# One sum of the preceding group beside each pair of scores, in the third and fourth layers' attention

## The chip, the core and the metric

The kernel runs on one core of one Trainium2 chip. The metric is the time of one execution of the whole program in microseconds on the device, as the median of several runs. An execution is one launch; everything from the inputs to the output of four layers is in it.

## The reference, cut to what matters

The program computes four layers on 3125 nodes with 256 features and 50000 edges that are sorted by their destination. Each layer is a graph step with a residual and then a network of experts with a residual. The third graph step (L2) and the fourth (L3) are attention over edges. For L3 the reference says:

```python
qkv = x @ Wqkv + bqkv
q, k, v = ...                                  # 16 heads of 8, 8 and 16 features
qe = q[s] * SCALE + (edge_attr @ Wq_rpe + bq_rpe)
ke = k[t] + (edge_attr @ Wk_rpe + bk_rpe)
compat = jnp.einsum('ehd,ehd->eh', qe, ke)     # one score for each edge and head
attn = _segment_softmax(compat, s, n)          # softmax over the edges of a node
msg = (v[t] * attn[..., None]).reshape(e, DIM)
out = jax.ops.segment_sum(msg, s, num_segments=n)
```

L2 does the same with 4 heads of 64 features; there the score is a product of key, query and a row for the edge's relation, one of 64, and its sums go by the edges' destinations.

## The kernel before, in words

The function `tile_attention` makes one such step. Its work comes in tiles of 128 edges, 16 tiles to a group, 26 groups for each of the two layers. In the trace the third layer's names begin with L2g_edges and the fourth's with L3g_edges. One iteration n of its loop does the scores of group n and the sums of group n - 1; two sets of buffers take turns. What each engine does in it:

- GpSimd gathers for each tile the 128 rows of the edges' other ends from HBM, into `other` (line 1667). Every fourth gather waits until the sum of the tile that lay in its place is done: the first four wait for sum 3 of the group that used the buffer last, the next for sum 7, then 11 and 15. (Sums are numbered 0 to 15 within a group.)
- SyncE loads flags, links and the places of the edges (`hot_t`, `kinds`, `record`). It waits for looks and for the tops of the scores.
- TensorE looks up, for a pair of tiles, the rows of the edges' own ends with one-hot matmuls (`look_unit`, lines 1801 and 1804 in L3, 1811 to 1813 in L2). It works two pairs ahead of VectorE, into two PSUM buffers that take turns. Between the looks it makes the sums of the preceding group (`sums`, line 1832): one matmul with a tile's one-hot as weights, into one of two PSUM banks in L2 and of three in L3. The matmul for sum k waits until the sum two (or three) before it was added. In the trace one such sum is two records.
- VectorE multiplies, for each of the eight pairs, the gathered rows by the looked-up ones (`key_of`, line 1965 or 1964), by the query (`times_query`, line 1971), and reduces to scores a pair later (line 1975). Between them it adds finished sums into the result that it holds in SBUF (`add`, line 2003); each add waits for its sum and for the add before it. In L3 it also weights the values of the preceding group (`weigh_pair`, line 2017).
- ScalarE takes exponentials, weights the values of the group in L2 (line 1767) and builds the one-hots of the preceding group's tiles (line 1724); the first half of the next build waits for sum 7.

After the eighth pair comes the part that this text calls the tail. TensorE waits for the last score, and turns the scores (line 1871), VectorE runs two scans over the edges to find each node's largest score (lines 2090 and 2095), TensorE brings the ends of the rows to one line (line 1887, in L3 1882), VectorE scans that line (2107 to 2121), TensorE carries the result back (1901, in L3 1896), VectorE takes the tops (2136, 2142), TensorE turns them back (1909), and VectorE takes the difference of score and top (2149), the last one of the group's steps. Into these steps are set sums 8 and 9, behind the turn, 10 and 11, behind the ends, and 12 to 15, behind the carry, and the adds for them.

The order on each engine is the order in which the code is written. Of the lines below, `size` is 16 and `pairs` and `tail` are 8; `additive` is the first layer's kind, which the function serves too.

Of the kernel before, what the change touches and what calls it, by code (L numbers as in the profile page):

```python
# [139 lines left out]
class Program:  # L140
# [1418 lines left out]
    def tile_attention(self, name, e, kind, heads, dim, table, acc, lookup, size, extra=None):  # L1559
# [11 lines left out]
        additive, attributes = kind == "additive", kind == "attributes"  # L1571
# [8 lines left out]
        tail = 8  # L1580
        pairs = size // 2
        units = 1 if additive else pairs
        ahead = 2
# [5 lines left out]
        with stack:  # L1589
# [182 lines left out]
            def _(pe):  # L1772
# [74 lines left out]
                def group(i, h, n, warm, last):  # L1847
                    had = warm or h > 0
                    past, past_h = n - 1, 1 - h
# [4 lines left out]
                    else:  # L1854
# [5 lines left out]
                        for u in range(pairs):  # L1860
                            if had and 2 * u < size - tail:
                                sums(past, past_h, (2 * u, 2 * u + 1))
                            on = u + ahead
                            if on < pairs:
                                if on % 4 == 0:
                                    block_of = blocks_of(n, 2 * on)
                                look_unit(n, h, on, had, block_of)
                    pe.wait_ge(scored, n + 1)
                    pe.sem_inc(passed, 1)
# [6 lines left out]
                    if had:  # L1876
                        sums(past, past_h, range(size - tail, size - tail + 2))
                    pe.wait_ge(chosen if attributes else scanned, n + 1)
# [41 lines left out]
            def _(dve):  # L1920
# [122 lines left out]
                def score_pairs(i, h, n, had):  # L2043
# [3 lines left out]
                    for u in range(pairs):  # L2047
                        key_made = key_of(i, h, n, u)
                        if had and 1 <= u <= 4:
                            add(past, 2 * u - 2, block_of)  # L2050
                        if had and attributes:
                            weigh_pair(past, 1 - h, u)
                        if u > 0:
                            reduced[u - 1] = own.fire(sum_by_head(n, u - 1))
                        times_query(u, key_made)
                        if had and 1 <= u <= 4:
                            add(past, 2 * u - 1, block_of)
                    dve.wait_ge(flags_in[h], 16 * flag_dmas * (i + 1))
                    if had:
                        mark_last(h)  # L2060
                    own.since(reduced[pairs - 2])
                    sum_by_head(n, pairs - 1).then_inc(scored, 1)

                def mark_last(h):
# [1655 lines left out]
```

## Time and profile before

| | |
|---|---|
| median of 3 runs | 6780.05 us (6776.12 to 6780.55) |
| profiled execution | 6780.17 us, its span 6778.5 us |
| mean granted TensorE clock | 0.777 of full speed |
| TensorE matmul busy | 4177.7 us (62%) |
| VectorE busy | 3476.5 us (51%) |
| GpSimd busy | 3166.3 us (47%) |
| ScalarE busy | 1796.1 us (26%) |

Busy shares are means over all the layers. The change touches two stretches of 771 and 731 us, so the rows below are of these stretches alone. In all views PE is TensorE (PEld its weight loads), DVE VectorE, ACT ScalarE, POOL GpSimd and SP SyncE. A granted clock of 1.00 is 2.4 GHz, 0.50 is 1.2 GHz, and what lies between them is a mean over a stretch that had both. A row with `xN` groups N records.

### The profile page before, as it was taken

The page shows a single profiled execution, that of the slowest core. Times are in us where ns is not written, and L with a number is a line of the kernel's source. Part 1 is how long each engine was busy: PE and PEld are TensorE (multiplying, and loading weights), DVE is VectorE, ACT ScalarE, POOL GpSimd, SP SyncE. Part 2 cuts the span into 40 slices and gives each one's busy share as a digit, 9 for nine tenths or more (in the row PEclk, how much of TensorE's full clock was granted, in tenths as well). Part 3 has the DMA queues.
Part 4 walks back from the last instruction along what each step waited for, and adds up shares of the span by engine and source line. Part 5 has one row for each costly group of instructions (what it writes and reads, how often), then busy time and mean ns, then how long its engine had stood idle before and what let it go on. Part 6 is the DMA issues. An engine that isn't in the chain of part 4 may idle for free. (4 is left out here: it accounts for less than half of the span.)

```text
span 6778.5 us, 73150 instructions
## 1 busy us (share of the span) xinstructions
PE 4177.7 (62%) x19320; PEld 3158.0 (47%) x19320; DVE 3476.5 (51%) x9078; ACT 1796.1 (26%) x5509; POOL 3166.3 (47%) x2990
## 2 busy tenths in 40 slices
PE   3444366617727764444984788863199806888865
PEld 3344244416614433443763455533188703666554
DVE  7685266631134444464223788864211125888833
ACT  2120255502200002111111677761122201232211
POOL 0382477525447760574760445420477323555400
PEclk9999677758956556566997778776599958999877
DMA  2212344305623330111112656530266534555400
GB/s 76 84 63 69 100 129 130 87 21 169 186 74 103 103 90 4 18 20 29 25 17 82 179 171 190 171 118 19 68 191 201 158 77 117 147 144 145 113 11 25
DMA packets 438985, 664.87 MB, mean 98 GB/s; under 512 B 177069, under 2 KB 310418, under 8 KB 436295
## 3 DMA queue, kind: packets, MB, share of 16 engines
q0 software_dynamic: 153952, 354.45, 20.0%
q1 hardware_dynamic: 263834, 287.63, 13.4%
q10 hardware_dynamic: 20800, 18.09, 0.9%
q8 instruction: 173, 2.83, 0.2%
q14 instruction: 226, 1.85, 0.1%
HBM read 598.14 MB, written 61.67 MB: 97 GB/s over the span
## 5 line engine op out<-in xcount | busy, mean ns | idle before, releaser
L1667 POOL DMA_INDIRECT L2g_edges_other<-L2g_table,L2g_edges_picks x416 | 396.4, 953 | 558.7 <-PE L2g_edges_sum_ps L1832 227.8
L1667 POOL DMA_INDIRECT L3g_edges_other<-L3g_table,L3g_edges_picks x416 | 426.9, 1026 | 434.9 <-PE L3g_edges_sum_ps L1832 173.0
L1667 POOL DMA_INDIRECT L0g_edges_other<-L0g_other,L0g_edges_picks x416 | 429.6, 1033 | 237.8 <-issue 114.6
L1488 PE MATMUL L1g_edges_sum_ps<-L1g_edges_other,L1g_edges_hot 128*125 128x257 f32 x832 | 390.1, 621 | 187.5 <-DMA L1g_edges_other<-L1g_rows,L1g_edges_picks 107.3
L1464 POOL DMA_INDIRECT L1g_edges_other<-L1g_rows,L1g_edges_picks x416 | 406.0, 976 | 195.8 <-issue 111.5
L1767 ACT ACTIVATE L2g_edges_other<-L2g_edges_other 128x64 f32<-128x64 f32 x1664 | 402.3, 333 | 0.1
L875 POOL DMA_INDIRECT L1f_gat_edges_other<-L1f_gat_other,L1f_gat_edges_record x256 | 257.0, 1004 | 309.6 <-DMA L1f_gat_edges_record<-gate_records 228.8
L1488 PEld LDWEIGHTS L1g_edges_sum_ps<-L1g_edges_other,L1g_edges_hot 128*125 128x125 f32 x832 | 222.9, 295 | 354.5 <-DMA L1g_edges_other<-L1g_rows,L1g_edges_picks 205.5
L1832 PE MATMUL L2g_edges_sum_ps<-L2g_edges_other,L2g_edges_hot 128*125 128x260 f32 x832 | 339.3, 540 | 12.3 <-ACT L2g_edges_other L1767 6.6
L1522 DVE TENSOR_TENSOR L1g_sums<-L1g_sums,L1g_edges_sum_ps 125x257 f32 x416 | 176.0, 423 | 299.1 <-PE L1g_edges_sum_ps L1488 290.1
L1832 PE MATMUL L0g_edges_sum_ps<-L0g_edges_other,L0g_edges_hot 128*125 128x264 f32 x832 | 292.8, 496 | 55.6 <-DVE all_XT L2003 38.1
L1767 ACT ACTIVATE L0g_edges_other<-L0g_edges_other 128x64 f32<-128x64 f32 x1248 | 299.2, 333 | 0.1
L1832 PE MATMUL L3g_edges_sum_ps<-L3g_edges_other,L3g_edges_hot 128*125 128x272 f32 x832 | 274.5, 459 | 37.4 <-DVE all_XT L2003 24.6
L1801 PE MATMUL L3g_edges_look_ps<-L3g_rpe,L3g_edges_attr_t 128*128 128x256 f32 x832 | 280.5, 420 | 23.4 <-DVE L3g_edges_product L1971 22.3
L576 POOL DMA_INDIRECT src_records<-L1f_experts_src_record,L1f_experts_src_place x204 | 259.2, 1271 | 74.8 <-issue 74.5
L547 POOL DMA_INDIRECT gate_records<-place_src_gate_pairs,place_src_gate_place x176 | 236.1, 1341 | 61.2 <-issue 57.9
L576 POOL DMA_INDIRECT src_records<-experts_tiles_src_record,_experts_tiles_src_place x196 | 231.9, 1183 | 59.7 <-issue 59.1
L1832 PEld LDWEIGHTS L0g_edges_sum_ps<-L0g_edges_other,L0g_edges_hot 128*125 128x125 f32 x832 | 176.0, 234 | 149.9 <-DVE all_XT L2003 110.3
L2003 DVE TENSOR_TENSOR all_XT<-all_XT,L0g_edges_sum_ps 125x264 f32 x416 | 178.5, 429 | 128.0 <-PE L0g_edges_sum_ps L1832 92.9
L3037 PE MATMUL L2f_experts_tiles_up<-L2f_experts_tiles_xt,L2f_experts_tiles_w1s 128*128 128x256 f32 x1088 | 242.0, 381 | 2.4 <-DVEq L3132 1.2
L3049 PE MATMUL L2f_experts_tiles_down<-L2f_experts_tiles_w2s,L2f_experts_tiles_hid 128*128 128x256 f32 x1088 | 241.5, 380 | 0.0
L1811 PE MATMUL L2g_edges_look_ps<-all_X,L2g_edges_hot_t 125*128 x832 | 177.2, 296 | 92.4 <-DVE L2g_edges_kinds L1954 59.4
(911 smaller groups left out, 10262.8 us busy)
## 6 DMA issues: line engine op xcount, KB each, us to landing
L2f_experts_tiles_w1s<-in_L_ffn_W SPq DMA_DIRECT2D x34, 1024.0 KB
L2f_experts_tiles_w2s<-in_L_ffn_W SPq DMA_DIRECT2D x34, 1024.0 KB
L0f_experts_tiles_w1s<-in_L_ffn_W SPq DMA_DIRECT2D x34, 512.0 KB
L0f_experts_tiles_w2s<-in_L_ffn_W SPq DMA_DIRECT2D x34, 512.0 KB, 4.3
L2g_edges_kinds<-to_dst_types SPq DMA_DIRECT2D x26, 512.0 KB
L0g_edges_hot_t<-to_dst_local_rows SPq DMA_DIRECT2D x13, 1000.0 KB
L2g_edges_hot_t<-to_dst_local_rows SPq DMA_DIRECT2D x26, 500.0 KB
L3g_edges_hot_t<-to_src_local_rows SPq DMA_DIRECT2D x26, 500.0 KB
```

The lines of the kernel that those rows point to most:

```text
L547: pool.indirect_dma_start(self.gate_records, bass.IndirectOffsetOnAxis(ap=place[:, c:c + 1], axis=0), pairs[:, c, :], None).then_inc(self. ...
L576: pool.indirect_dma_start(self.src_records, bass.IndirectOffsetOnAxis(ap=place[:, c:c + 1], axis=0), record[:, c, :], None).then_inc(self. ...
L875: pool.indirect_dma_start(other[h][:, k, :], None, other_table, bass.IndirectOffsetOnAxis(ap=other_index[h](k), axis=0)).then_inc(gathered ...
L1464: pool.indirect_dma_start(other[h][:, k, 0:width], None, table, bass.IndirectOffsetOnAxis(ap=picks[h][:, k:k + 1], axis=0)).then_inc(gathe ...
L1488: nc.tensor.matmul(sum_ps[k % 4][:], hot[h][:, k, :], other[h][:, k, :], start=True, stop=True)\
L1667: pool.indirect_dma_start(other[h][:, k, 0:rows_w], None, table, bass.IndirectOffsetOnAxis(ap=picks[h][:, k:k + 1], axis=0)).then_inc(gath ...
L1767: nc.scalar.activation(other[h][:, k, at_j], other[h][:, k, at_j], ACT.Copy, scale=other[h][:, k, width + j:width + j + 1]).then_inc(weigh ...
L1801: nc.tensor.matmul(to[:, j, :], attr_t[h][:, k // 4, :], extra[:, k % 4, :], start=True, stop=False)
L1832: nc.tensor.matmul(sum_ps[k % banks][:], hot[:, k, :], other[h][:, k, 0:cell], start=True, stop=True).then_inc(summed, 1)
L2003: tt(here, here, sum_ps[k % banks][:].unsqueeze(1), ALU.add).then_inc(added, 1)
L3037: ins = nc.tensor.matmul(up[m % 4][:, 0:SLOTS], w1s[h][:, c, 128 * m:128 * (m + 1)], xt[h][:, c, :], start=(c == 0), stop=(c == KC - 1))
L3049: ins = nc.tensor.matmul(down[k][:, 0:D], hid[h][:, m, 128 * k:128 * (k + 1)], w2s[h][:, m, :], start=(m == 0), stop=(m == hc - 1))
```

## The change

In the third and fourth layers each of the eight pairs of the loop now has one sum on TensorE: sum u stands ahead of the look two pairs on. Before, the first four pairs had two each. A ninth sum, sum 8, follows at the loop's end, ahead of the wait for the last score; only sum 9 is left behind the turn. On VectorE pairs 1 to 7 have one add each, between the key product and the reduce; before, pairs 1 to 4 had two, one there and one behind the query product. The eighth add follows the last reduce, ahead of the build of the next one-hot, and the ninth stays where it was, between the two scans in L2 and behind them in L3. The first layer keeps its order. The lines of the changed file are one more from line 1582 on, and three more behind TensorE's loop.

```diff
@@ -1579,6 +1579,7 @@
         links_n = 2 * size
         tail = 8
         pairs = size // 2
+        while_turned = 1 if additive else 2
         units = 1 if additive else pairs
         ahead = 2
         rows_ring = 1 if additive else 2
@@ -1858,13 +1859,15 @@
                                 block_of = blocks_of(n, 2 * u)
                             look_unit(n, h, u, had, block_of)
                         for u in range(pairs):
-                            if had and 2 * u < size - tail:
-                                sums(past, past_h, (2 * u, 2 * u + 1))
+                            if had:
+                                sums(past, past_h, (u,))
                             on = u + ahead
                             if on < pairs:
                                 if on % 4 == 0:
                                     block_of = blocks_of(n, 2 * on)
                                 look_unit(n, h, on, had, block_of)
+                        if had:
+                            sums(past, past_h, (pairs,))
                     pe.wait_ge(scored, n + 1)
                     pe.sem_inc(passed, 1)
                     for b in range(sets):
@@ -1874,7 +1877,7 @@
                     if attributes and not last:
                         turn_attributes(i + h, 1 - h)
                     if had:
-                        sums(past, past_h, range(size - tail, size - tail + 2))
+                        sums(past, past_h, range(size - tail + while_turned - 1, size - tail + 2))
                     pe.wait_ge(chosen if attributes else scanned, n + 1)
                     pe.sem_inc(passed, 1)
                     if attributes:
@@ -2046,20 +2049,20 @@
                         block_of = blocks_of(past, 0)
                     for u in range(pairs):
                         key_made = key_of(i, h, n, u)
-                        if had and 1 <= u <= 4:
-                            add(past, 2 * u - 2, block_of)
+                        if had and u > 0:
+                            add(past, u - 1, block_of)
                         if had and attributes:
                             weigh_pair(past, 1 - h, u)
                         if u > 0:
                             reduced[u - 1] = own.fire(sum_by_head(n, u - 1))
                         times_query(u, key_made)
-                        if had and 1 <= u <= 4:
-                            add(past, 2 * u - 1, block_of)
                     dve.wait_ge(flags_in[h], 16 * flag_dmas * (i + 1))
                     if had:
                         mark_last(h)
                     own.since(reduced[pairs - 2])
                     sum_by_head(n, pairs - 1).then_inc(scored, 1)
+                    if had:
+                        add(past, pairs - 1, block_of)
 
                 def mark_last(h):
                     own.fire(ts(at_last[:], self.places[0:lanes, :], joins[h][:, 1:2], None, ALU.is_equal))
```

TensorE in L2, from the last matmuls of the eighth pair's look to the turning back, before. In these rows `look_ps` is the looked-up pair, `sum_ps` a sum and `turn_ps` the room of the turns:

```order
L1811 MATMUL L2g_edges_look_ps<-L2g_piece,L2g_edges_hot_t 128x256
L1812 MATMUL L2g_edges_look_ps<-L2g_relations,L2g_edges_kinds 128x64
L1813 MATMUL L2g_edges_look_ps<-L2g_relations,L2g_edges_kinds 128x64
L1871 MATMUL L2g_edges_turn_ps<-all_ident,L2g_edges_score 64x128
L1832 MATMUL L2g_edges_sum_ps<-L2g_edges_other,L2g_edges_hot 125x260 x2
L1887 MATMUL L2g_edges_turn_ps<-all_ident,L2g_edges_most 1x64 x2
L1832 MATMUL L2g_edges_sum_ps<-L2g_edges_other,L2g_edges_hot 125x260 x2
L1901 MATMUL L2g_edges_turn_ps<-L2g_edges_ones,L2g_edges_line_most 64x1 x2
L1832 MATMUL L2g_edges_sum_ps<-L2g_edges_other,L2g_edges_hot 125x260 x4
L1909 MATMUL L2g_edges_turn_ps<-all_ident,L2g_edges_top 128x64
```

And now:

```order
L1812 MATMUL L2g_edges_look_ps<-L2g_piece,L2g_edges_hot_t 128x256
L1813 MATMUL L2g_edges_look_ps<-L2g_relations,L2g_edges_kinds 128x64
L1814 MATMUL L2g_edges_look_ps<-L2g_relations,L2g_edges_kinds 128x64
L1833 MATMUL L2g_edges_sum_ps<-L2g_edges_other,L2g_edges_hot 125x260 x3
L1874 MATMUL L2g_edges_turn_ps<-all_ident,L2g_edges_score 64x128
L1833 MATMUL L2g_edges_sum_ps<-L2g_edges_other,L2g_edges_hot 125x260
L1890 MATMUL L2g_edges_turn_ps<-all_ident,L2g_edges_most 1x64 x2
L1833 MATMUL L2g_edges_sum_ps<-L2g_edges_other,L2g_edges_hot 125x260 x2
L1904 MATMUL L2g_edges_turn_ps<-L2g_edges_ones,L2g_edges_line_most 64x1 x2
L1833 MATMUL L2g_edges_sum_ps<-L2g_edges_other,L2g_edges_hot 125x260 x4
L1912 MATMUL L2g_edges_turn_ps<-all_ident,L2g_edges_top 128x64
```

Three sums (6, 7 and 8) come behind the last look and ahead of the turn, where there were none, and one is behind it where there were two.

VectorE in L2, from the eighth pair's key product to the build of the next one-hot, before (`product` from `other` is the key product, `all_XT` with `sum_ps` an add, an ISA row the setting of its address, `hot_t` the build):

```order
L1965 TENSOR_TENSOR L2g_edges_product<-L2g_edges_other,L2g_edges_look_ps 128x512
L1975 TENSOR_REDUCE L2g_edges_score<-L2g_edges_product 128x2x4
L1971 TENSOR_TENSOR L2g_edges_product<-L2g_edges_product,L2g_edges_look_ps 128x512
L2065 TENSOR_SCALAR L2g_edges_at_last<-all_places,L2g_edges_joins 1x125
L2066 TENSOR_SCALAR L2g_edges_not_last<-all_places,L2g_edges_joins 1x125
L1975 TENSOR_REDUCE L2g_edges_score<-L2g_edges_product 128x2x4
L1994 TENSOR_LOAD tiles_to_dst_blocks
L1950 TENSOR_SCALAR L2g_edges_hot_t<-L2g_edges_hot_t,all_lane 125x2048
```

And now:

```order
L1968 TENSOR_TENSOR L2g_edges_product<-L2g_edges_other,L2g_edges_look_ps 128x512
L2006 ISA
L2006 TENSOR_TENSOR all_XT<-all_XT,L2g_edges_sum_ps 125x260
L1978 TENSOR_REDUCE L2g_edges_score<-L2g_edges_product 128x2x4
L1974 TENSOR_TENSOR L2g_edges_product<-L2g_edges_product,L2g_edges_look_ps 128x512
L2068 TENSOR_SCALAR L2g_edges_at_last<-all_places,L2g_edges_joins 1x125
L2069 TENSOR_SCALAR L2g_edges_not_last<-all_places,L2g_edges_joins 1x125
L1978 TENSOR_REDUCE L2g_edges_score<-L2g_edges_product 128x2x4
L2006 ISA
L2006 TENSOR_TENSOR all_XT<-all_XT,L2g_edges_sum_ps 125x260
L1997 TENSOR_LOAD tiles_to_dst_blocks
L1953 TENSOR_SCALAR L2g_edges_hot_t<-L2g_edges_hot_t,all_lane 125x2048
```

The eighth pair got an add between its key product and the reduce, and a second one comes behind the last reduce. What follows the build, an add between the scans among it, is the same.

TensorE in L3, the same place as the first, before (`attr_ps` is the turning of the next edges' features):

```order
L1804 MATMUL L3g_edges_look_ps<-all_XH,L3g_edges_hot_t 128x128
L1871 MATMUL L3g_edges_turn_ps<-all_ident,L3g_edges_score 128x128 x2
L1839 MATMUL L3g_edges_attr_ps<-all_ident,L3g_edges_record 128x128 x4
L1832 MATMUL L3g_edges_sum_ps<-L3g_edges_other,L3g_edges_hot 125x272 x2
L1882 MATMUL L3g_edges_turn_ps<-L3g_edges_spread,L3g_edges_head_of 16x32 x2
L1832 MATMUL L3g_edges_sum_ps<-L3g_edges_other,L3g_edges_hot 125x272 x2
L1896 MATMUL L3g_edges_turn_ps<-L3g_edges_line_most,L3g_edges_row_of_head 128x32 x2
L1832 MATMUL L3g_edges_sum_ps<-L3g_edges_other,L3g_edges_hot 125x272 x4
L1909 MATMUL L3g_edges_turn_ps<-all_ident,L3g_edges_top 128x128 x2
```

And now:

```order
L1805 MATMUL L3g_edges_look_ps<-all_XH,L3g_edges_hot_t 128x128
L1833 MATMUL L3g_edges_sum_ps<-L3g_edges_other,L3g_edges_hot 125x272 x3
L1874 MATMUL L3g_edges_turn_ps<-all_ident,L3g_edges_score 128x128 x2
L1840 MATMUL L3g_edges_attr_ps<-all_ident,L3g_edges_record 128x128 x4
L1833 MATMUL L3g_edges_sum_ps<-L3g_edges_other,L3g_edges_hot 125x272
L1885 MATMUL L3g_edges_turn_ps<-L3g_edges_spread,L3g_edges_head_of 16x32 x2
L1833 MATMUL L3g_edges_sum_ps<-L3g_edges_other,L3g_edges_hot 125x272 x2
L1899 MATMUL L3g_edges_turn_ps<-L3g_edges_line_most,L3g_edges_row_of_head 128x32 x2
L1833 MATMUL L3g_edges_sum_ps<-L3g_edges_other,L3g_edges_hot 125x272 x4
L1912 MATMUL L3g_edges_turn_ps<-all_ident,L3g_edges_top 128x128 x2
```

Here too three sums moved ahead of the turn, of which one came from behind it and two from earlier in the loop.

## Rows read from the trace of the kernel before

**Rows 1.** Both attention stretches: start:end, us, busy us (xcount) by engine, PEclk, DMA share, GB/s.
```profile
3767.00:4538.00 771.00, 635.61 (x3166) 389.70 (x3163) 647.97 (x1462) 581.04 (x2182) 365.75 (x384) 0.80 0.57 167
5714.00:6445.00 731.00, 601.70 (x3313) 439.65 (x3311) 643.25 (x1820) 212.68 (x572) 396.35 (x384) 0.91 0.52 136
```

**Rows 2.** Tile view of the last difference: duration ns min/median/max, first and last start.
```profile
L2149 DVE TENSOR_TENSOR L2g_edges_args<-L2g_edges_score,L2g_edges_turn_ps x26: 212/214/221, 3762.8 to 4517.9; 128x64 f32<-128x64 f32 x26
...
L2149 DVE TENSOR_TENSOR L3g_edges_args<-L3g_edges_score,L3g_edges_turn_ps x26: 412/414/420, 5709.3 to 6427.5; 128x256 f32<-128x256 f32 x26
```

**Rows 3.** VectorE's waits in L2g: us in total, times, longest us.
```profile
DVE all_XT L2003 <- PE L2g_edges_sum_ps L1832: 67.4, 134, 4.4
...
DVE L2g_edges_product L1965 <- DMA L2g_edges_other<-L2g_table,L2g_edges_picks: 5.6, 5, 2.1
```

**Rows 4.** VectorE's waits in L3g.
```profile
DVE all_XT L2003 <- PE L3g_edges_sum_ps L1832: 26.5, 89, 1.0
DVE all_XT L2003 <- DVE all_XT L2003: 17.2, 85, 0.6
```

**Rows 5.** TensorE's waits, L2g and L3g.
```profile
PE L2g_edges_turn_ps L1871 <- DVE L2g_edges_score L1975: 86.4, 25, 5.4
...
PE L3g_edges_turn_ps L1871 <- DVE L3g_edges_score L1975: 64.2, 25, 2.6
```

**Rows 6.** VectorE timeline, L2g: start us, us, what, [idle before <-releaser].
```profile
4144.30 0.69 DVE L1965 TENSOR_TENSOR L2g_edges_product<-L2g_edges_other,L2g_edges_look_ps 128x512 f32<-128x512 f32 x1 [0.76 <-DMA L2g_edges_other<-L2g_table,L2g_edges_picks]
...
4150.58 0.43 DVE L2003 TENSOR_TENSOR all_XT<-all_XT,L2g_edges_sum_ps 125x260 f32 x1 [0.65 <-PE L2g_edges_sum_ps L1832]
```

**Rows 7.** VectorE timeline, L3g.
```profile
6058.66 0.44 DVE L2003 TENSOR_TENSOR all_XT<-all_XT,L3g_edges_sum_ps 125x272 f32 x1 [0.32 <-PE L3g_edges_sum_ps L1832]
...
6077.51 0.44 DVE L2003 TENSOR_TENSOR all_XT<-all_XT,L3g_edges_sum_ps 125x272 f32 x1 [0.47 <-PE L3g_edges_sum_ps L1832]
...
6084.95 0.41 DVE L2149 TENSOR_TENSOR L3g_edges_args<-L3g_edges_score,L3g_edges_turn_ps 128x256 f32<-128x256 f32 x1
...
6113.07 0.41 DVE L2149 TENSOR_TENSOR L3g_edges_args<-L3g_edges_score,L3g_edges_turn_ps 128x256 f32<-128x256 f32 x1
```

**Rows 8.** TensorE timeline, L3g pair loop.
```profile
6057.82 1.15 PE L1832 MATMUL L3g_edges_sum_ps<-L3g_edges_other,L3g_edges_hot 128*125 128x272 f32 x4 [0.62 <-DVE L3g_edges_other L2017]
...
6060.07 1.13 PE L1832 MATMUL L3g_edges_sum_ps<-L3g_edges_other,L3g_edges_hot 128*125 128x272 f32 x4
6061.04 0.59 PE L1801 MATMUL L3g_edges_look_ps<-L3g_rpe,L3g_edges_attr_t 128*128 128x256 f32 x2
```

**Rows 9.** Stretches around two turns of L2g, columns as in rows 1.
```profile
4145.00:4149.00 4.00, 0.03 (x1) 0.00 (x0) 4.00 (x9) 4.00 (x17) 0.66 (x1) 0.94 0.65 222
...
4154.00:4158.50 4.50, 4.50 (x14) 2.62 (x13) 2.79 (x9) 0.20 (x1) 2.85 (x3) 0.50 0.32 85
...
3824.50:3831.00 6.50, 6.50 (x29) 3.94 (x29) 3.72 (x8) 6.50 (x29) 3.81 (x4) 0.50 0.80 215
```

**Rows 10.** TensorE timeline, L2g: two sums at either clock.
```profile
4138.86 1.19 PE L1832 MATMUL L2g_edges_sum_ps<-L2g_edges_other,L2g_edges_hot 128*125 128x260 f32 x4
...
4149.27 2.03 PE L1832 MATMUL L2g_edges_sum_ps<-L2g_edges_other,L2g_edges_hot 128*125 128x260 f32 x4
```

**Rows 11.** VectorE timeline, L2g: starts of the last difference of five groups.
```profile
3794.56 0.21 DVE L2149 TENSOR_TENSOR L2g_edges_args<-L2g_edges_score,L2g_edges_turn_ps 128x64 f32<-128x64 f32 x1
...
3823.90 0.21 DVE L2149 TENSOR_TENSOR L2g_edges_args<-L2g_edges_score,L2g_edges_turn_ps 128x64 f32<-128x64 f32 x1
...
3855.82 0.22 DVE L2149 TENSOR_TENSOR L2g_edges_args<-L2g_edges_score,L2g_edges_turn_ps 128x64 f32<-128x64 f32 x1
...
4100.60 0.21 DVE L2149 TENSOR_TENSOR L2g_edges_args<-L2g_edges_score,L2g_edges_turn_ps 128x64 f32<-128x64 f32 x1
...
4128.83 0.21 DVE L2149 TENSOR_TENSOR L2g_edges_args<-L2g_edges_score,L2g_edges_turn_ps 128x64 f32<-128x64 f32 x1
```

**Rows 12.** GpSimd timeline, L2g: the first gather behind the eleventh and twelfth sum.
```profile
4154.87 0.95 POOL L1667 DMA_INDIRECT L2g_edges_other<-L2g_table,L2g_edges_picks  x1 [9.21 <-PE L2g_edges_sum_ps L1832]
```

## The prediction

> **What bounds the kernel now.** I read the stretches' table first [rows 1]. In the third layer's attention (L2g, 771 us) VectorE is busy 648 us and TensorE 636; in the fourth layer's (L3g, 731 us) 643 and 602. Neither engine is full: they hand work to each other. The clock column is the second thing to see: TensorE got 0.80 of its full speed in L2g and 0.91 in L3g. The tile view gives the period of a group, from the first and last start of its last difference [rows 2]: (4517.9 - 3762.8)/25 = 30.2 us in L2g and (6427.5 - 5709.3)/25 = 28.73 us in L3g. A change worth 0.1 us a group is 2.5 us a stage.
>
> The waits by engine come next. In L2g VectorE waits 67.4 us for the sums [rows 3], in L3g 26.5 us [rows 4]. TensorE's largest wait is for the last score, before it turns the scores: 86.4/25 = 3.5 us a group in L2g, 64.2/25 = 2.6 in L3g [rows 5]. So VectorE sets the pace in the pair loop, while TensorE stands at the loop's end; behind the turn TensorE has eight sums left and VectorE waits for them. The change moves one of those eight, and spreads the other sums, into that stand.
>
> **The change part by part.** No operation is added or dropped: 16 sums and 16 adds a group as before. Ahead of the turn now stand nine sums, not eight; ahead of the last score seven adds, not eight (the eighth right behind it, the ninth where it was).
>
> A, L2g, the ninth sum is done before the turn. Its add waits 0.65 us between the two scans [rows 6]; nothing else is late there, since the sum was issued before the group's adds reached it, and all behind it on VectorE starts that much earlier. TensorE's ends, carries and sums 10 to 15 start earlier by the same, having one sum less in front. 25 x 0.65 = -16 us. Bounds: 0, if a later wait takes it up, and -25 x 0.65.
>
> B, L2g, key products come earlier. The seventh pair's key product needs the last four gathered tiles. Before it VectorE now does five adds, not eight. An add holds it about 0.34 us (4150.58 to the next start [rows 6] bounds it: 0.43 us at most), so that key product comes 1.0 us earlier, measured from the group's start. Its gathers start with sum 15 of the preceding group, which moves with the group. In five groups this key product already waits for the gathers, 5.6 us in all [rows 3], 0.76 in one [rows 6]. Where it waits, the 1.0 us is lost again (the work moved behind it is not hidden, only done later). Bounds: 0 and 25 x 1.0 = +25. Five of 25 wait now and some more must be within 1 us of it; I take 8 of 25, +8 us.
>
> C, L3g, the ninth and tenth sums. In about half of the groups their adds wait, the tenth 0.47 us in the one shown [rows 7], of which 0.2 us would go to the preceding add in any case (17.2 us in 85 waits [rows 4]). With one sum of the two gone from behind the turn both waits go: about 0.5 x 25 groups x 2 adds x 0.27 = -7 us. Bounds 0 and, by the row of totals [rows 4], -26.5.
>
> D, L3g, the pair loop. There an add stood 0.32 us for its sum even where only one pair of sums preceded it [rows 7]. Now a sum stands between every two looks. The chain that TensorE and VectorE make is: query product, the look two pairs on, a sum, its add, weighting, reduce, query product. By the starts of consecutive blocks [rows 8] two sums take 6061.04 - 6060.07 = 0.97 us, so one 0.49, and a pair's look 6060.07 - 6057.82 - 0.97 = 1.28. The first add began 6058.66 - 6057.82 = 0.84 us after its sum. I estimate 0.33 us for each of VectorE's small operations here (the row's 0.44 less what the next one overlaps) and 0.60 for the weighting. Look 1.28, sum to add 0.84, add, weighting, reduce and query product 1.6, a semaphore 0.2: 3.92 us for two pairs, against VectorE's own work, twice (4 x 0.33 + 0.60) = 3.84. It builds up by 0.08 us every second pair from the second on, two or three times, and a part is hidden where TensorE waited for the query product before: +0.12 x 25 = +3 us. Bounds: 0, and seven adds that each wait 0.32, 25 x 7 x 0.32 = +56, which the chain above makes improbable.
>
> E, the clock. This is the largest term and the least known. The windows of one L2g group show the clock at 0.94 while TensorE stood (0.03 us busy of 4.0), then 0.50 with TensorE full, to the end of the tail; in another group it is still 0.50 at 3824.5 to 3831, over the next group's first looks [rows 9]. A pair of sums takes 2.03 us at that level, 1.19 at the other [rows 10]. The place of the low stretch decides its price. From the starts of the last difference [rows 11]: 28.2 us for a group whose clock came back within the tail (4100.60 to 4128.83), 29.3 where the tail alone was low (3794.56 to 3823.90), 31.9 where the first looks were low as well (3823.90 to 3855.82). Of the 25 such periods eight are over 31.7. Now three sums of 0.6 us, 1.8 in all, stand in or near that stand. They cut it to pieces. In L2g the ninth sum waits for the seventh add (two banks), which VectorE gives in the eighth pair, so the last piece is about 1.4 us by my count of what VectorE still has to do; in L3g, with three banks, 1.6 to 1.8 us. In the row group the clock fell only when the stand was over. So with a shorter stand I expect it to fall still, but 1 to 2 us later, and as the tail has one sum less at its start, the low stretch lies further towards the next group's first looks, where it costs 31.9 - 29.3 = 2.6 us a group. I take five more of the 25 groups, 5 x 2.6 = +13 us. In L3g the fast group is 28.12 (6084.95 to 6113.07 [rows 7]) and the mean 28.73, so the clock costs 0.6 a group now; I take as much again, +15. Bounds: all groups at the fast rows' period, 25 x (28.2 - 30.2) + 25 x (28.1 - 28.73) = -66; all L2g groups as the worst, 25 x (31.9 - 30.2) = +43, and L3g doubled, +15: +58.
>
> The Trainium skill weighs in here, page "TensorE: Matmul & The Clock Gate", section "What's actually happening": it says that "the default state is throttled, and activity releases the throttle". The trace agrees that the clock falls behind the one long stand of a group. By that rule taken alone, filling the stand would keep the clock up and speed the kernel; that is the first rival below.
>
> F, at nothing: sum 3 comes about 2.4 us later and sum 7 at the loop's end, so the eight gathers that wait for them on the GpSimd queue start later. Its cover is that queue's own stand, 9.21 us ahead of the gather at 4154.87 [rows 12]; moved gathers fill it, 5 us for four. Without that cover each microsecond would come out at B's key product. The build of the one-hot on ScalarE waits for sum 7 too; ScalarE's next product is needed only a group later. The SyncE loads wait for looks and tops alone, and do not move.
>
> Sum: -16 + 8 - 7 + 3 + 13 + 15 = +16 us. On the profiled execution's 6780.17 us this is 6796; the median of the runs, 6780.05, is the same within 0.2 us. So **6796 us**, with 6785 to 6812 as the likeliest case's own range.
>
> **The rivals.** First, the other side: the clock stays up through the tail, since TensorE's longest stand falls from 3.5 us to 1.4. Price: every L2g group as the 28.2 row and every L3g group as the 28.1 row, in which A and C are contained, -66 us: 6714; half of the groups, 6747. With E's costs gone the small terms stand at -12, so from the second group kept up it can be told as faster. For it: the fall follows the stand. Against: the stand does not vanish, the matmuls in the pair loop leave TensorE partly idle, and the sum that would have followed the turn is gone from the tail.
>
> Second, E is nothing and the small terms remain: -16 + 8 - 7 + 3 = -12, 6768 us. It is also the case in which waits removed are met by the tail's other waits. For it: the clock's stretches already scatter from group to group.
>
> Third, the gathers bind in every L2g group: B is +25 instead of +8, 6813 us. For it: the waits of five groups. Against: only five.
>
> **How the numbers follow.** What can be told from no change is 0.2%, 13.6 us. The forecast has 0.40, the clock kept up 0.20, the cancelling 0.25, the binding gathers 0.15. Slower by over 0.2%: three quarters of the first and all of the last, 0.45. Faster: the second, and a fifth of the third, 0.25. Within: 0.30. The range cuts half of the clock rival and the far end of the gathers: 6748 to 6826.
>
> **What would show it.** A: no wait of the add between the two scans. B: the key products' wait for gathers, 5.6 us before, at 10 to 20. C: the sum waits in L3g below 20. E: the granted clock of the two stretches at or under 0.80 and 0.91, and more first key products that wait over 1 us for looks. The periods should be near 30.3 and 29.1. If both clocks rise by 0.03 or more, the forecast has the wrong sign and the first rival holds; if neither clock nor periods move, the second.

## The result, and the profile after

The changed kernel takes 6825.41 us (median of 6, 6810.87 to 6842.12) against 6779.57 us of the kernel before beside it (6768.98 to 6783.65). The ratio is 1.0072, with a 95% interval from 1.0054 to 1.0090: slower by 0.7%, 46 us where +16 was forecast. Its profiled execution has a span of 6825.5 us and a mean granted clock of 0.771.

The two stretches of the changed kernel, with the columns of [rows 1]:

```profile
3770.00:4546.00 776.00, 669.02 (x3167) 386.41 (x3165) 648.34 (x1462) 582.20 (x2184) 383.95 (x384) 0.79 0.59 166
...
5728.00:6495.00 767.00, 655.76 (x3313) 456.94 (x3312) 649.18 (x1823) 209.90 (x573) 386.77 (x384) 0.86 0.50 130
```

VectorE's busy time is what it was. TensorE is busy 669 and 656 us where it was 636 and 602, with the same matmuls, and its clock fell from 0.80 to 0.79 and from 0.91 to 0.86. The last differences of the groups, which answer to [rows 2]:

```profile
L2152 DVE TENSOR_TENSOR L2g_edges_args<-L2g_edges_score,L2g_edges_turn_ps x26: 212/214/220, 3766.3 to 4526.1; 128x64 f32<-128x64 f32 x26
...
L2152 DVE TENSOR_TENSOR L3g_edges_args<-L3g_edges_score,L3g_edges_turn_ps x26: 412/414/421, 5723.6 to 6474.9; 128x256 f32<-128x256 f32 x26
```

L2g has a period of (4526.1 - 3766.3)/25 = 30.39 us, before 30.20: +5 us over 25 groups. L3g has (6474.9 - 5723.6)/25 = 30.05, before 28.73: +33 us. Of the 47 us between the two spans the other 9 lie outside these 50 periods: 3.5 ahead of the first one of L2g and 6.1 between the two layers' periods. VectorE's waits in L2g [rows 3], then in L3g [rows 4]:

```profile
DVE all_XT L2006 <- PE L2g_edges_sum_ps L1833: 65.0, 133, 4.4
DVE L2g_edges_product L1968 <- PE L2g_edges_look_ps L1814: 34.4, 43, 1.5
...
DVE L2g_edges_product L1968 <- DMA L2g_edges_other<-L2g_table,L2g_edges_picks: 4.5, 7, 0.9
```

```profile
DVE L3g_edges_product L1967 <- PE L3g_edges_look_ps L1805: 50.1, 38, 2.3
DVE all_XT L2006 <- PE L3g_edges_sum_ps L1833: 23.3, 77, 0.8
...
DVE all_XT L2167 <- PE L3g_edges_factor_ps L1918: 8.4, 18, 0.5
```

In L3g the key product now waits 50.1 us for looks, before 13.1. TensorE's waits for VectorE in L2g and L3g [rows 5]:

```profile
PE L2g_edges_turn_ps L1874 <- DVE L2g_edges_score L1978: 38.8, 25, 1.6
...
PE L2g_edges_turn_ps L1890 <- DVE L2g_edges_most L2098: 19.5, 25, 1.0
...
PE L3g_edges_turn_ps L1874 <- DVE L3g_edges_score L1978: 46.3, 25, 1.9
PE L3g_edges_turn_ps L1885 <- DVE L3g_edges_spread L2102: 31.5, 25, 1.6
PE L3g_edges_turn_ps L1899 <- DVE L3g_edges_line_most L2118: 10.1, 20, 0.8
```

The stand ahead of the turn shrank from 3.5 to 1.55 us a group in L2g and from 2.6 to 1.85 in L3g. (A stand is time in which TensorE waits for another engine.) Behind the turn are new ones. The longest is ahead of the ends: 31.5/25 = 1.26 us in L3g and 0.8 in L2g. Before, it was 0.2 us in L2g, and in L3g almost none:

```profile
PE L3g_edges_turn_ps L1882 <- DVE L3g_edges_spread L2099: 1.3, 4, 0.6
```

One L3g group on TensorE's timeline, from the turn (L1874) to the next looks (L1802), shows where they are:

```profile
5989.53 0.41 PE L1874 MATMUL L3g_edges_turn_ps<-all_ident,L3g_edges_score 128*128 128x128 f32 x2 [1.85 <-DVE L3g_edges_score L1978]
...
5990.22 0.62 PE L1833 MATMUL L3g_edges_sum_ps<-L3g_edges_other,L3g_edges_hot 128*125 128x272 f32 x2
5992.07 0.28 PE L1885 MATMUL L3g_edges_turn_ps<-L3g_edges_spread,L3g_edges_head_of 128*16 128x32 f32 x4 [1.23 <-DVE L3g_edges_spread L2102]
...
5993.94 1.01 PE L1899 MATMUL L3g_edges_turn_ps<-L3g_edges_line_most,L3g_edges_row_of_head 16*128 16x32 f32 x4 [0.48 <-DVE L3g_edges_line_most L2118]
5994.89 3.99 PE L1833 MATMUL L3g_edges_sum_ps<-L3g_edges_other,L3g_edges_hot 128*125 128x272 f32 x8
...
6000.18 1.22 PE L1802 MATMUL L3g_edges_look_ps<-L3g_rpe,L3g_edges_attr_t 128*128 128x256 f32 x2
```

And the granted clock of the same group, in windows with the columns of [rows 9]:

```profile
5985.00:5989.50 4.50, 2.68 (x16) 1.79 (x15) 4.47 (x13) 2.24 (x8) 2.59 (x4) 1.00 0.40 119
5989.50:5993.80 4.30, 2.70 (x16) 1.76 (x16) 3.94 (x13) 1.70 (x3) 2.92 (x3) 1.00 0.53 144
5993.80:5999.20 5.40, 5.26 (x14) 3.83 (x14) 4.17 (x15) 0.51 (x2) 3.83 (x4) 0.52 0.50 142
5999.20:6005.00 5.80, 5.80 (x26) 4.49 (x26) 2.48 (x7) 3.97 (x11) 3.81 (x4) 0.57 0.68 160
```

Up to 5993.8 the clock is 1.00, though TensorE works only 2.7 of each 4.3 to 4.5 us there. In the third window it falls, just ahead of TensorE's longest unbroken piece of the tail, eight records of sums in 3.99 us, and it stays low over the first looks (1.22 us where such a block takes 0.65 to 0.70). In the kernel before the low stretch lay elsewhere. In this L3g group of it the two sums behind the ends are slow (1.66 us, against 1.13 [rows 8]), and the first looks are fast again:

```profile
5987.70 0.41 PE L1871 MATMUL L3g_edges_turn_ps<-all_ident,L3g_edges_score 128*128 128x128 f32 x2 [2.57 <-DVE L3g_edges_score L1975]
...
5990.72 1.66 PE L1832 MATMUL L3g_edges_sum_ps<-L3g_edges_other,L3g_edges_hot 128*125 128x272 f32 x4
...
5996.83 0.70 PE L1801 MATMUL L3g_edges_look_ps<-L3g_rpe,L3g_edges_attr_t 128*128 128x256 f32 x2
```

In the changed kernel VectorE pays for the slow looks, from the last difference to the next key product:

```profile
5999.38 0.41 DVE L2152 TENSOR_TENSOR L3g_edges_args<-L3g_edges_score,L3g_edges_turn_ps 128x256 f32<-128x256 f32 x1
...
6003.11 0.42 DVE L1967 TENSOR_TENSOR L3g_edges_product<-L3g_edges_other,L3g_edges_look_ps 128x256 f32<-128x256 f32 x1 [2.32 <-PE L3g_edges_look_ps L1805]
```

It waits 2.32 us where 0.75 is the usual. In 17 of the 25 L3g groups that wait is between 2.25 and 2.9 us, with periods of 30.3 to 31.7. They come in rows, eleven groups and then six; the other eight have 28.1 to 29.2. The group from 6090.8 to 6118.9, one of 28.1, has the same stands behind the turn, and the clock stays up in its tail (the carry takes 0.60 us, not 1.01):

```profile
6111.87 0.28 PE L1885 MATMUL L3g_edges_turn_ps<-L3g_edges_spread,L3g_edges_head_of 128*16 128x32 f32 x4 [1.23 <-DVE L3g_edges_spread L2102]
...
6113.74 0.60 PE L1899 MATMUL L3g_edges_turn_ps<-L3g_edges_line_most,L3g_edges_row_of_head 16*128 16x32 f32 x4 [0.48 <-DVE L3g_edges_line_most L2118]
```

So the stands alone do not decide whether the clock falls. In L2g the first looks are slow in 14 of 25 groups, before in eight.

### The profile page after: what moved, and what is told of

It reads as the page before. It is cut to its first block and busy times, and to the rows that moved or that the text cites. A ratio compares the mean times of both kernels' runs of the same rounds, so it can differ in the third digit from the quotient of the medians.

```text
span 6825.5 us, 73150 instructions
## 1 busy us (share of the span) xinstructions
PE 4273.6 (63%) x19320; PEld 3175.9 (47%) x19320; DVE 3481.9 (51%) x9078; ACT 1793.9 (26%) x5509; POOL 3169.3 (46%) x2990
## 3 DMA queue, kind: packets, MB, share of 16 engines
q14 instruction: 226, 1.85, 0.1%
## 5 line engine op out<-in xcount | busy, mean ns | idle before, releaser
L1802 PE MATMUL L3g_edges_look_ps<-L3g_rpe,L3g_edges_attr_t 128*128 128x256 f32 x832 | 303.1, 449 | 9.4 <-DVE L3g_edges_product L1974 5.7
L1833 PE MATMUL L3g_edges_sum_ps<-L3g_edges_other,L3g_edges_hot 128*125 128x272 f32 x832 | 296.0, 477 | 11.1 <-DVE all_XT L2006 6.3
```

The costliest lines, as they stand in the source:

```text
L1802: nc.tensor.matmul(to[:, j, :], attr_t[h][:, k // 4, :], extra[:, k % 4, :], start=True, stop=False)
L1833: nc.tensor.matmul(sum_ps[k % banks][:], hot[:, k, :], other[h][:, k, 0:cell], start=True, stop=True).then_inc(summed, 1)
```

## The experiments

Theory 1: one sum less behind the turn leaves TensorE standing in the tail; the clock falls in mid-tail and takes the last sums and the next group's first looks with it. Theory 2: the new order in the pair loop, one sum, one look, one add, costs by its hand-offs. Each kernel was timed beside the kernel before.

| kernel | us | before | ratio (95%) |
|---|---|---|---|
| ninth sum back behind the turn | 6788.42 | 6778.41 | 1.0014 (1.0003 to 1.0026) |
| ninth sum moved, loop as before | 6814.41 | 6778.41 | 1.0054 (1.0041 to 1.0067) |
| change in the fourth layer alone | 6806.99 | 6778.41 | 1.0044 (1.0032 to 1.0057) |
| change in the third layer alone | 6791.62 | 6778.41 | 1.0021 (1.0011 to 1.0031) |
| changed, idle matmuls both sides of the turn | 6770.47 | 6771.69 | 0.9988 (0.9975 to 1.0001) |
| changed, idle matmuls ahead alone | 6789.36 | 6771.69 | 1.0015 (1.0003 to 1.0028) |
| changed, idle matmuls behind alone | 6753.98 | 6771.69 | 0.9966 (0.9953 to 0.9979) |
| before, idle matmuls ahead | 6753.15 | 6771.69 | 0.9971 (0.9958 to 0.9983) |
| changed, idle matmuls through the tail | 6754.10 | 6776.19 | 0.9965 (0.9951 to 0.9978) |
| before, idle matmuls ahead and in the tail | 6733.58 | 6776.19 | 0.9938 (0.9925 to 0.9951) |

**The ninth sum back behind the turn.** Against the changed kernel:

```diff
-        while_turned = 1 if additive else 2
+        while_turned = 1
...
-                        if had:
-                            sums(past, past_h, (pairs,))
```

> One sum beside each pair stays, but the ninth sum is back behind the turn, so the tail has its eight sums again. Theory 1 (the tail is thinned out, TensorE stands in it, and its clock falls in mid-tail and stays low over the next group's first looks): with the sum back the 1.2 us stand behind the turn goes, the L3g period is back at 28.6 to 29.0 us and its clock at 0.90 or more; the kernel is within 15 us of the one before (6770 to 6795). Theory 2 (the interleaving of one sum, one look and one add costs in the pair loop): the loss stays, L3g period 29.8 or more, kernel 6810 to 6830.

Its L3g stretch, and TensorE's waits there:

```profile
5724.00:6461.00 737.00, 622.09 (x3308) 426.78 (x3307) 646.92 (x1821) 210.94 (x573) 390.75 (x384) 0.91 0.52 135
```

```profile
PE L3g_edges_turn_ps L1872 <- DVE L3g_edges_score L1976: 57.8, 25, 2.4
...
PE L3g_edges_turn_ps L1883 <- DVE L3g_edges_spread L2100: 7.0, 13, 0.9
```

The wait for the ends is 7.0 us in all, not 31.5, the clock is 0.91 again, and the L3g period (6441.0 - 5719.5)/25 = 28.86 us. 36 of the 46 us are gone. What theory 1 forecast came true; about 10 us are left for the spreading of the sums over the loop.

**Only the ninth sum moved.** Against the kernel before:

```diff
+                        if had:
+                            sums(past, past_h, (pairs,))
...
-                        sums(past, past_h, range(size - tail, size - tail + 2))
+                        sums(past, past_h, range(size - tail if additive else size - tail + 1, size - tail + 2))
```

> The loop is as before, two sums beside each of the first four pairs; only the ninth sum is moved ahead of the last score. Theory 1: the tail is thinned out as in the changed kernel, TensorE stands about 0.5 to 1.2 us before the ends, and part or all of the loss appears: L3g period 29.3 to 30.7, kernel 6790 to 6830; the stand ahead of the turn is longer than in the changed kernel (2.1 against 1.85 us in L3g), so the clock may fall at the turn in more groups, and then the loss is smaller. Theory 2: no loss, the waits of the ninth add are saved, 6750 to 6770.

```profile
5721.00:6476.00 755.00, 649.67 (x3313) 473.31 (x3312) 644.58 (x1823) 212.84 (x573) 396.79 (x384) 0.83 0.52 132
```

The L3g period is (6455.6 - 5716.8)/25 = 29.55 us. One edit of a few lines, which takes away VectorE's wait between the scans, makes 36 us of loss, and the clock of L3g is 0.83. Theory 2 said a gain here. It falls as the main cause. By the medians the two experiments agree: the ninth sum is worth 36 us, the spreading 10. The profiles agree less well: in L3g alone the ninth sum makes 25 x (29.55 - 28.73) = +20 us of the changed kernel's +33, and the spreading +3.

**One layer at a time.** Both kernels choose by kind; the layer left out keeps the code before:

```diff
+        evenly = kind == "attributes"
+        while_turned = 2 if evenly else 1
...
-                            if had:
+                            if had and evenly:
                                 sums(past, past_h, (u,))
+                            elif had and 2 * u < size - tail:
+                                sums(past, past_h, (2 * u, 2 * u + 1))
```

> The change in the fourth layer alone. By the two profiles L3g holds (30.05 - 28.73) x 25 = 33 us of the loss: theory 1 expects 6805 to 6825, L3g period 29.7 to 30.4, with runs of groups locked at 30.7. If the loss were spread over both layers alike: about 6800.

> The change in the third layer alone. By the two profiles L2g holds (30.39 - 30.20) x 25 = 5 us: 6775 to 6795, with an L2g period of 30.2 to 30.6, no add wait between the scans, 4 to 8 key products that wait for gathers and 12 to 15 groups whose first key product waits 1.5 us. If the rest of the measured loss (46 us less 33) is of this layer: 6790 to 6800.

The fourth layer alone costs 29 us, the third 13; together 42 of the 46. The third's 13 is more than the 5 of the profile. In the profile of the first of these two kernels L2g, which it leaves as before, has 29.8 us a group where the profile of before had 30.2: a single profile's L2g is uncertain by about 10 us, and its cost is known to that only. In the profile of the third layer alone L2g has (4525.6 - 3762.2)/25 = 30.54.

**Idle matmuls.** If stands make the clock fall, filling them must bring the time back, although it adds work. The filler writes PSUM that nobody reads; its place and number differ from kernel to kernel:

```diff
+                def fill(times):
+                    for _ in range(times):
+                        nc.tensor.matmul(factor_room[:, 256:384], self.ident[:, 0:NP], self.ident[:], start=True, stop=True)
...
+                    if had and not additive:
+                        fill(6 if attributes else 4)       # "ahead"
                     pe.wait_ge(scored, n + 1)
...
+                    if had and not additive:
+                        fill(4 if attributes else 2)       # "behind"
                     pe.wait_ge(chosen if attributes else scanned, n + 1)
```

Both places:

> The changed kernel with idle matmuls (128x128, into PSUM that nobody reads) where TensorE would stand: ahead of the wait for the last score 4 in L2g and 6 in L3g, behind the sum that follows the turn 2 and 4. They add work and compute nothing. Theory 1 (the clock falls because of the stands around the turn and takes the tail and the first looks with it): the clock rises to 0.93 or more in L3g and 0.90 in L2g, the L3g period goes to 28.1 to 28.6 and L2g to 28.3 to 29.3, the kernel to 6700 to 6760. Theory 2 (the hand-offs of the new order cost): the loss stays or grows, since idle matmuls only add work: 6820 to 6860.

Ahead alone:

> The changed kernel with the idle matmuls ahead of the wait for the last score alone (4 in L2g, 6 in L3g). Theory 1 with the stand in the tail as cause: L3g still falls in mid-tail, since the 1.2 us stand behind the turn is left; L3g period 29.5 or more, kernel 6790 to 6830. If instead the stand ahead of the turn alone decides: L3g period near 28.5, kernel under 6780. Theory 2: 6820 or more.

L3g's stretch, and TensorE's waits in it:

```profile
5722.00:6494.00 772.00, 694.50 (x3612) 498.61 (x3610) 648.16 (x1822) 209.88 (x573) 386.14 (x384) 0.85 0.50 129
```

```profile
PE L3g_edges_turn_ps L1891 <- DVE L3g_edges_spread L2108: 31.9, 25, 1.6
...
PE L3g_edges_turn_ps L1880 <- DVE L3g_edges_score L1984: 13.5, 25, 0.6
```

The stand ahead of the turn is down to 0.5 us, and in this execution the clock is 0.85 and the period 30.3, no better than unfilled: 19 groups in a row have the slow first looks. But this execution is the slowest of its twelve, 6827.48 us at a mean clock of 0.775; the other eleven took 6769.92 to 6802.99 us at 0.783 to 0.790, where the changed kernel had 0.770 to 0.776. The median, 6789.36, just under the range that theory 1 gave it, is 0.15% above the kernel before, where the changed kernel is 0.72%. So this filling gives back most of the loss in the usual execution, of which there is no profile, and nothing in this one. What the profile shows is that the clock can fall in mid-tail without a long stand ahead of the turn.

Behind alone:

> The changed kernel with the idle matmuls behind the turn alone (2 in L2g, 4 in L3g), in the stands of 0.8 and 1.26 us that the change made. Theory 1 with the tail's stand as cause: L3g loses most of its loss, period 28.3 to 29.0, kernel 6775 to 6800. If the stand ahead of the turn decides, the fall comes at the turn as before, and the fills run at the lower clock: L3g 28.7 to 29.5. Theory 2: 6820 or more.

The same stretch, and the filler (L1846) on TensorE's timeline:

```profile
5695.00:6422.00 727.00, 601.81 (x3514) 424.21 (x3513) 646.86 (x1822) 210.31 (x573) 388.50 (x384) 0.98 0.53 137
```

```profile
5995.70 0.41 PE L1878 MATMUL L3g_edges_turn_ps<-all_ident,L3g_edges_score 128*128 128x128 f32 x2 [1.95 <-DVE L3g_edges_score L1984]
...
5996.84 1.74 PE L1846 MATMUL L3g_edges_factor_ps<-all_ident 128*125 128x128 f32 x8
...
5998.50 0.39 PE L1891 MATMUL L3g_edges_turn_ps<-L3g_edges_spread,L3g_edges_head_of 128*16 128x32 f32 x4
```

Eight records of idle matmuls between the tenth sum and the ends, nothing else, bring L3g to 0.98 and to (6402.2 - 5690.8)/25 = 28.46 us, with the stand ahead of the turn left at 1.95 in this group. The L3g loss is gone. The kernel is faster than the one before, and 21 us under the range expected of it. Both places together reach the same L3g period (28.47), but in L2g the period is 29.8 against 29.2 with the fill behind alone, and the kernel missed the 6700 to 6760 that I expected of it. In that profile the first looks of L2g are slow in 13 groups, with the fill behind alone in one; why more filler puts the low stretch there was not separated.

**Idle matmuls in the kernel before**, 10 and 8 ahead of the turn:

> The kernel before with idle matmuls in its one stand ahead of the turn (10 in L2g for 3.5 us, 8 in L3g for 2.6). Theory 1: the clock stays up through turn and tail, L2g period 28.2 to 28.8, L3g 28.1 to 28.4, kernel 6710 to 6745, faster than both kernels. Theory 2 says nothing on the clock: 6780, or more by the idle matmuls that run past the last score.

It measured 6753.15, 8 us over the range, with L3g at 28.3 and 0.98, L2g at 29.6 and 0.89, where 28.2 to 28.8 was expected. So in the old order filling the one stand ahead of the turn is enough in L3g and not in L2g.

**Through the tail, in both orders.** 2 more idle matmuls stand ahead of the carry:

> The changed kernel with idle matmuls behind the turn (3 in L2g, 4 in L3g) and 2 more behind sums 10 and 11, ahead of the carry, where 0.5 us of stand was left. Theory 1 (clock): L2g's clock goes from 0.88 to 0.93 or more and its period from 29.2 to 28.6 or so, L3g to 28.2 to 28.5; kernel 6735 to 6755. If the gathers bind in L2g once its clock is up, its period stays at 29.0 or more with 25 us or more of waits of the key products for gathers, and the kernel at 6750. Against theory 1: slower than the kernel with the 2 and 4 alone (6754) by more than 15 us.

> The kernel before with idle matmuls ahead of the wait for the last score (6 in L2g, 8 in L3g), behind the turn (2 and 2) and ahead of the carry (2 and 2). Theory 1: both clocks 0.93 or more, L2g period 28.6 to 29.3, L3g 28.1 to 28.3, kernel 6730 to 6750, no slower than the changed kernel with its idle matmuls. If idle matmuls that overrun a wait cost more than the clock gives: L2g period 29.6 or more, 6755 to 6775.

The last differences in the changed order, and two of VectorE's waits in L2g, of the key products for gathers and of the first step on the line for the ends:

```profile
L2160 DVE TENSOR_TENSOR L2g_edges_args<-L2g_edges_score,L2g_edges_turn_ps x26: 213/216/222, 3758.3 to 4497.3; 128x64 f32<-128x64 f32 x26
...
L2160 DVE TENSOR_TENSOR L3g_edges_args<-L3g_edges_score,L3g_edges_turn_ps x26: 412/414/422, 5690.0 to 6401.8; 128x256 f32<-128x256 f32 x26
```

```profile
DVE L2g_edges_product L1976 <- DMA L2g_edges_other<-L2g_table,L2g_edges_picks: 28.7, 22, 2.2
...
DVE L2g_edges_line L2118 <- PE L2g_edges_turn_ps L1896: 10.1, 19, 1.3
```

And in the order before:

```profile
L2159 DVE TENSOR_TENSOR L2g_edges_args<-L2g_edges_score,L2g_edges_turn_ps x26: 213/215/222, 3761.4 to 4473.9; 128x64 f32<-128x64 f32 x26
...
L2159 DVE TENSOR_TENSOR L3g_edges_args<-L3g_edges_score,L3g_edges_turn_ps x26: 412/414/421, 5668.0 to 6375.7; 128x256 f32<-128x256 f32 x26
```

```profile
DVE L2g_edges_product L1975 <- DMA L2g_edges_other<-L2g_table,L2g_edges_picks: 11.1, 11, 2.7
...
DVE L2g_edges_line L2117 <- PE L2g_edges_turn_ps L1895: 2.4, 7, 0.4
```

In L3g the clock is 0.98 in both, and the orders themselves can be compared: 28.47 against 28.31 us, +4 us a stage for the changed order. In L2g it is 29.56 against 28.50, +26 us; 28.7 us of waits for gathers in 22 groups against 11.1 in 11 account for 18 of it, and the waits of the line's first step, ahead of which the idle matmuls stand, for another 8. This is no clean comparison of the orders, since L2g's clock is not the same, and the idle matmuls stand in other places. In the changed order it is 0.90, and not the 0.93 that I expected:

```profile
3762.00:4517.00 755.00, 639.22 (x3416) 393.05 (x3415) 646.34 (x1462) 581.64 (x2184) 397.39 (x384) 0.90 0.60 171
```

The changed order came out as the second case of its expectation, where the gathers bind, 4 us above the 6750 given. The kernel before with idle matmuls is the fastest of all, 6733.58 us, 0.6% under the kernel before and 1.3% under the changed one. Its clocks:

```profile
3765.00:4494.00 729.00, 618.85 (x3667) 407.67 (x3666) 648.74 (x1462) 581.76 (x2185) 365.95 (x384) 0.95 0.61 177
...
5672.00:6396.00 724.00, 627.29 (x3916) 487.09 (x3913) 643.33 (x1824) 213.14 (x573) 392.55 (x384) 0.98 0.53 138
```

## Why the prediction was wrong

The direction was right (slower, the likeliest case); the size was a third of what came. The measured time stands inside the range, at its very end, by luck: that end was set for the rival in which the gathers bind, and in the changed kernel they do not. By its terms:

- A, L2g's ninth add: the wait is gone as forecast. No add waits between the scans any more; the 0.65 us of 25 groups [rows 6], 15.9 us in all, are saved there. But most of that comes back: the adds of sums 0 to 2 wait 10.8 us instead of 4.6, behind slow first looks in more groups, and those of sums 12 to 15 wait 41.9 instead of 34.4. The total of sum waits is 65.0, before 67.4. In the two kernels filled through the tail the add between the scans waits 3.8 us in the order before and never in the changed one, so with the clock up A is worth 4 us.
- B, the gathers in L2g: +8 forecast; in the changed kernel their waits are 4.5 us against 5.6, so nothing. The mechanism is there all the same: filled through the tail, 22 groups wait, as the third rival had it. The slow first looks hide it: in none of the changed kernel's 14 groups with slow first looks does a key product wait for gathers, in seven of the other eleven one does.
- C, L3g's ninth and tenth adds: right. Their waits fall from 11.3 us to the 5.2 that go to the add before, 0.21 in each group: -6 where -7 was forecast. The sign given for it did not come, sum waits in L3g of 23.3 us and not below 20, since the last add now waits 8.1 us behind slow sums.
- D, L3g's pair loop: +3 forecast, +4 measured between the two filled kernels, in which C's waits are the same.
- E, L2g's clock: five more groups with slow first looks forecast, six more measured. But L2g's unchanged code had eight such groups in the profile of before and four in that of the fourth layer alone, so six is little more than what profiles differ by. With A, B and E the forecast for L2g was +5 us, and the profiles say +5; since A came back and B did not come, and the third layer alone cost 13 us, this match is luck.
- E, L3g's clock: this is the step that failed. "I take as much again, +15" was to be 33 - (4 - 6) = about 35. That the low stretch would come later and lie over the first looks was forecast rightly in kind. But I put it at 1 to 2 us later and in five groups of L2g, and had no row for L3g. I argued from the stand ahead of the turn alone and asked whether it would still be long enough. I did not ask what TensorE would do between the turn and the ends with one sum of 0.5 us there instead of two. With the clock up, the two sums and the turning of the features filled that time; one leaves 1.26 us free (31.5/25). In 17 of 25 groups the clock, up at the turn, falls in mid-tail, 4.4 us behind the turn in the group shown, and so lies over the last four sums and the first looks: waits of 2.32 us at the first key product and 0.5 at the factor, a period of 30.7 where 28.1 is possible.
- The bound of that term was wrong as well. The trace of before had an L3g group of 6084.95 - 6054.78 = 30.17 us, and I set the upper end by doubling the mean's excess instead. By such a row it would have been 25 x (30.17 - 28.73) = +36.

```profile
6054.78 0.41 DVE L2149 TENSOR_TENSOR L3g_edges_args<-L3g_edges_score,L3g_edges_turn_ps 128x256 f32<-128x256 f32 x1
...
6084.95 0.41 DVE L2149 TENSOR_TENSOR L3g_edges_args<-L3g_edges_score,L3g_edges_turn_ps 128x256 f32<-128x256 f32 x1
```

- F, at nothing: nothing in the runs speaks against it. In the changed order filled through the tail, the gather queue stood 2.8 us ahead of the gathers that follow the twelfth sum (4053.67 in its trace), so it had caught up.

Of the rivals, the first (the clock kept up through the tail) did not come by itself, and its price of 66 us was too high: with the tail filled in the order before, L2g has 28.50 and L3g 28.31 us a group, 53 us less in the two stages, and the kernel takes 43 us less than the one before. The rule of the Trainium skill, page "TensorE: Matmul & The Clock Gate", section "What's actually happening", that activity releases the throttle, agrees with the kernels filled behind the turn (from 0.86 to 0.98 in L3g by idle matmuls alone).

That the L3g loss comes from the clock's low stretch in the tail and over the first looks, and not from the order of the hand-offs, is shown by the kernels filled behind the turn: the order is the changed one, the clock 0.98 and the loss gone. What is not shown is why the L3g groups fall into rows of eleven and six in that state, while others with the same stands do not, and how much of the loss each of the two stands carries: filling either one brought time back.

## What to carry to other kernels

Before work is moved off a stretch where an engine seems late, ask what that engine will do there at its high clock. In this kernel one matmul of 0.5 us that filled a hand-off was worth 36 us of 6780, more than the waits that its move removed. And where a granted clock under 1 stands beside short stands, try idle matmuls in them first: without touching the order they gave 0.6%, and they uncover the costs that the slow clock hides, as the gathers here. When executions of one kernel differ by tens of us, look where the profiled one stands among them before you read its profile as the usual one.

## What the runs showed of the hardware

The clock did not fall behind the longest stand. In the changed kernel's group shown above it was 1.00 through a stand of 1.85 us and one of 1.23, and fell behind a third of 0.48 us; in other groups it stayed up with the same three. With the first stand filled the profiled execution, the slowest of twelve, still had 0.85 in L3g, while the median lost most of its excess (1.0072 to 1.0015); with the second filled L3g had 0.98, and the ratio was 0.9966. That idle matmuls of 1.74 us in a group of 28 are repaid by 30.05 - 28.46 = 1.6 us a group I had not expected either.
